# Filler products in the turn that drains a layer, and one gather fewer per layer, in a two-layer graph attention kernel

## The diff under test

In turn 26 of each layer TensorE gets products of the identity with two weight matrices, 128 x 256 in fp32, written to `bZ[0]`, which nobody reads any more: one after the work of group 0, two after group 1, five, three, two and one after groups 2 to 5, fourteen in all. Ahead of the first stands a wait until all groups' `fT` (layer 2) or `h1` (layer 1) are made. The last tile is not gathered in either layer; the wait of `z_sum` for that group's gathers asks for 16 less. TensorE then transposes and multiplies what an earlier chunk left in that part of `xsrc`; its edges are padding.

```diff
@@ -23,7 +23,10 @@
 NB = 121
 LEAD = 56
 TAIL = 256
+FILL = {0: 1, 1: 2, 2: 5, 3: 3, 4: 2, 5: 1}
 SORTED = "dst lies in [0, N], its padding at N"
+TILES = -(-E // P)
+SHORT = NT - TILES
 
 
 class Layer:
@@ -508,7 +511,8 @@
                         if again:
                             pool.wait_ge(L.num_made, (c - XB) * GC + g + 1)
                             pool.sem_inc(pool_passed, 1)
-                        for i in range(g * TG, g * TG + TG):
+                        ends = isinstance(c, int) and c == CH - 1 and g == GC - 1
+                        for i in range(g * TG, g * TG + TG - (SHORT if ends else 0)):
                             pool.indirect_dma_start(
                                 xsrc[b][:, i, 0:width], None, table,
                                 bass.IndirectOffsetOnAxis(ap=idx_slot[b][:, i:i + 1], axis=0)
@@ -718,7 +722,10 @@
                         mm(bZ[s][:, :], ni, xsT[s][:, :], start=False, stop=False)
                     else:
                         uses = rounds + (L.uses_before[b] + 1)
-                        pe.wait_ge(L.gathered[b][g], uses * (16 * TG))
+                        short = 0
+                        if b == (CH - 1) % XB and g == GC - 1:
+                            short = SHORT * (L.n - 1 + (isinstance(c, int) and c == CH - 1))
+                        pe.wait_ge(L.gathered[b][g], uses * (16 * TG) - 16 * short)
                         for i in range(TG):
                             mm(bZ[s][:, i * P:i * P + P], xsrc[b][:, g * TG + i, P:2 * P], ident[:, :],
                                       start=False, stop=False, is_transpose=True, skip_group_check=True)
@@ -809,7 +816,12 @@
                                   start=True, stop=True)
                     last.then_inc(L.proj_made, 1)
 
+                def keep_busy(count):
+                    for _ in range(count):
+                        mm(bZ[0][:, 0:2 * P], ident[:, :], wts[:, 0:2, :], start=True, stop=True)
+
                 def turn(c, b, rounds, front, soft):
+                    fill = FILL if isinstance(c, int) and c == CH else {}
                     for g in range(GC):
                         n = c * GC + g
                         if front:
@@ -840,6 +852,10 @@
                             partial(c - 2 if late else c - 1, (g - LAG) % GC, (b - (2 if late else 1)) % XB)
                         if soft and g == 3:
                             row_to_cols(c - 1, 5, SCD, sumC, sumD)
+                        if g in fill:
+                            if g == 0:
+                                pe.wait_ge(L.f_made if L.h1_out is None else L.h1_made, NG)
+                            keep_busy(fill[g])
 
                 if L.n == 1:
                     transposed_rows(0)
```

## What the kernel has to compute

```python
def _egat_conv(x, e, src, dst, W_ni, W_nj, W_fij, W_node, attn):
    f = (x @ W_ni.T)[src] + (x @ W_nj.T)[dst] + e @ W_fij.T
    f = jax.nn.leaky_relu(f, negative_slope=0.2)
    score = f @ attn
    a = softmax of score over the edges of one dst     # written out with segment_max and segment_sum
    h = x @ W_node.T
    h_out = jax.ops.segment_sum(h[src] * a[:, None], dst, num_segments=N)
    return (h_out, f)

h0, h1 = _egat_conv(x, e, src, dst, W1_..., attn1)
h0 = relu(h0) + x
h1 = relu(h1) + e
h0b, _ = _egat_conv(h0, h1, src, dst, W2_..., attn2)
return layernorm(x + h0b + x)
```

## The kernel as it stood

| | |
|---|---|
| median of 3 runs | 2198.85 us (2197.93 to 2201.05) |
| the profiled execution | 2200.26 us, its span 2198.5 us |
| busy, share of the span | PE 84%, PEld 56%, DVE 68%, ACT 19%, POOL 73% |
| mean granted clock of TensorE | 0.925 of the full clock |
| drain of layer 1: last scores begin, last row sums added | 1063.24 us, 1095.20 us |
| first gather of layer 2 | 1102.98 us |
| drain of layer 2: last scores begin, last row sums added | 2158.51 us, 2189.41 us |

### Its profile

How to read it: one execution, slowest core, us unless ns; L and a number is a source line. 1 busy time by engine, 2 the same in 40 slices (tenths; PEclk the granted TensorE clock), 3 DMA queues, 4 the chain that set the end, 5 groups by cost and what they waited for, 6 DMA issues and landing times.

```text
span 2198.5 us, 43084 instructions
## 1 busy us (share of the span) xinstructions
PE 1836.5 (84%) x10640; PEld 1242.0 (56%) x10640; DVE 1498.0 (68%) x5518; ACT 421.6 (19%) x844; POOL 1594.9 (73%) x1673
## 2 busy tenths in 40 slices
PE   5699999889888888888868788888888888888887
PEld 3366666556555555655734555555555555555555
DVE  6587888777777777777635666666666666666665
ACT  2221121111111111111111112212222122121121
POOL 7777777777777777777177777777777777777770
PEclk9898999998999999999679999999999999999996
DMA  9898998888888888888356676666666666666661
GB/s 315 257 271 268 279 291 275 265 250 259 258 253 244 262 256 254 255 254 259 114 170 194 191 200 196 194 198 197 191 198 196 193 197 195 199 195 198 197 187 32
DMA packets 349639, 486.89 MB, mean 221 GB/s; under 512 B 114316, under 2 KB 215220, under 8 KB 349550
## 3 DMA queue, kind: packets, MB, share of 16 engines
q1 hardware_dynamic: 236515, 248.47, 37.4%
q0 software_dynamic: 78848, 214.02, 33.8%
q10 hardware_dynamic: 34203, 23.55, 3.6%
HBM read 407.95 MB, written 81.38 MB: 223 GB/s over the span
## 4 chain that ended last, share of the span: by engine, by line
POOL 54%; issue 18%; PE 17%; DMA 4%; DVE 4%; ACTq 1%; POOLq 1%; ACT 0%; DVEq 0%; SPq 0%
POOL xsrc L512 54%; PE pair L754 5%; PE bSC L743 4%; PE pair L715 3%; PE pair L723 2%; DMA xsrc<-h_table,idx_slot 2%; DMA proj<-xsrc 1%; DMA xsrc<-x_table,idx_slot 1%; PE pair L727 1%; ACTq L547 1%; PE pair L718 1%; PE bX L808 1%; DVE amat L1039 1%; DVE h L1155 0%; PE bXT L788 0%
## 5 line engine op out<-in xcount | busy, mean ns | idle before, releaser
L512 POOL DMA_INDIRECT xsrc<-h_table,idx_slot x832 | 794.3, 955 | 299.9 <-issue 250.8
L512 POOL DMA_INDIRECT xsrc<-x_table,idx_slot x768 | 734.4, 956 | 234.1 <-issue 229.2
L618 ACT ACTIVATE zc<-pair 128x512 f32<-128x512 f32 x416 | 248.4, 597 | 1588.0 <-PE pair L727 1580.9
L723 PEld LDWEIGHTS pair<-ident,xsrc 128*128 128x128 f32 x1600 | 195.6, 150 | 541.7 <-DMA xsrc<-h_table,idx_slot 303.7
L715 PE MATMUL pair<-edge_in,wts 128*128 128x512 f32 x832 | 486.2, 668 | 17.9 <-DMA window<-proj 17.9
L723 PE MATMUL pair<-ident,xsrc 128*128 128x128 f32 x1600 | 274.5, 298 | 244.8 <-DMA xsrc<-h_table,idx_slot 164.4
L743 PE MATMUL bSC<-fT,attn_at 128*32 128x128 f32 x3328 | 475.0, 289 | 0.2 <-DVE fT L1152 0.2
L1152 DVE TENSOR_TENSOR fT<-pair,zc 128x512 f32<-128x512 f32 x416 | 285.4, 686 | 270.3 <-ACT zc L618 268.8
L754 PEld LDWEIGHTS pair<-amat,xsrc 128*128 128x128 f32 x3328 | 435.2, 202 | 58.9 <-issue 48.8
L754 PE MATMUL pair<-amat,xsrc 128*128 128x42 f32 x3328 | 466.4, 294 | 0.2
L743 PEld LDWEIGHTS bSC<-fT,attn_at 128*32 128x32 f32 x3328 | 347.8, 115 | 108.9 <-issue 94.1
(11 more groups left out here) (146 smaller groups left out, 1273.0 us busy)
## 6 DMA issues: line engine op xcount, KB each, us to landing
edge_in<-eT SPq DMA_DIRECT2D x208, 256.0 KB
rel_bc<-relrow_g SPq DMA_DIRECT2D x416, 128.0 KB
h1T<-h SPq DMA_DIRECT2D x208, 256.0 KB
edge_in<-h1T SPq DMA_DIRECT2D x208, 256.0 KB
window<-proj SPq DMA_DIRECT2D x416, 32.0 KB
xsrc<-h_table,idx_slot POOLq DMA_INDIRECT x832
xsrc<-x_table,idx_slot POOLq DMA_INDIRECT x768
hx<-xT SPq DMA_DIRECT2D x48, 121.0 KB
```

The lines of the kernel that those rows point to most:

```text
L512: pool.indirect_dma_start(xsrc[b][:, i, 0:width], None, table, bass.IndirectOffsetOnAxis(ap=idx_slot[b][:, i:i + 1], axis=0)).then_inc(L.g ...
L618: nc.scalar.mul(zc[s][:, :], bZ[s][:, :], SLOPE).then_inc(L.z_scaled, 1)
L723: mm(bZ[s][:, i * P:i * P + P], xsrc[b][:, g * TG + i, P:2 * P], ident[:, :], start=False, stop=False, is_transpose=True, skip_group_check ...
```

## On the chip

The kernel now needs 0.51% less time.

The changed kernel takes 2188.72 us (median of 7 runs, 2184.99 to 2194.70) where the kernel before, run beside it, takes 2200.14 us (7 runs, 2197.47 to 2201.47). The ratio is 0.9949, its 95% interval 0.9933 to 0.9964: faster by 0.4 to 0.7%. The forecast was 2189.8 us in a range of 2185 to 2196.

A forecast was written before the change was run, and what follows sets the result against it. GpSimd's successive gathers took over half the span, and TensorE at half clock bounded the drains' ends. 2200.26 - 4.2 - 3.1 - 1.25 - 1.57 = 2190.1 and 2198.85 - 9.35 = 2189.5 gave a forecast of 2189.8 us, range 2185 to 2196.

The forecast's parts named there:

- drain of layer 1: End of layer 1: fillers hold the full clock until behind the slab, saving 4.2 us, or 5.3 without the later fall.
- drain of layer 2: End of layer 2: fillers hold the full clock until behind the slab, saving 3.1 us, or 4.1 without the later fall.
- wait of the last transposes: Layer 2's last group: with one gather left out, TensorE's wait of 2.39 us shrinks by 1.25 us.
- fall of the clock ahead of the last scores: Layer 2, behind that wait: the clock should hold, giving 1.57 us where an execution has this fall; half counted, 0.8.
- 1.1 for the fall: Layer 1's drain: clock falls some 5 us behind the slab's products, so the last two partials run at 1.69 us.
- the step of 1.15: Layer 1's drain: time taken for each of eight partials at the full clock, 1.02 us plus some hand-over.
- with two buffers part of each hand-over will show: Both drains: TensorE and VectorE run nearly level, so each partial takes 1.15 (layer 1) or 1.20 us (layer 2).
- The clock holds to the end: Rival, both drains: partials cannot lift the clock but keep it, through the last slabs: 2184.8 us; chance 10%.
- The clock falls earlier: Rival: clock falls inside one drain's turn, or right behind the slab in both, costing 4 to 5 us: about 2194; 20%.
- Late fillers: Rival: fillers run at half clock and overrun their waits, 5.3 us per layer on the path: about 2207 us; 5%.

The follow-up runs named there:

- the kernel that holds the clock to the end: The change plus one filler before the second small transposes and one behind each layer's last seven partials (160 columns layer 1, 256 layer 2): 2183.65 us, ratio 0.9922.
- the second profile: A second trace, from running the change again unaltered; that rerun took 2188.59 us (6 runs), ratio 0.9944 to the kernel before.
- the fillers alone: The change with its fourteen fillers per layer, but the last tile gathered again: 2192.19 us, ratio 0.9974 to the kernel before.
- the gather alone: The change without any fillers, the last tile still not gathered: 2196.03 us, ratio 0.9987 to the kernel before.
- half the fillers: The change with seven wide fillers per layer in place of fourteen: 2199.24 us, ratio 0.9994 to the kernel before.
- the narrow fillers: The change with 23 fillers of 42 columns in place of 14 of 256: 2202.58 us, ratio 1.0015 to the kernel before.
- the one more filler: The change plus one 256-column filler between the partial of group 6 of chunk 24 and the small transposes: 2188.11 us, ratio 0.9944.

## Afterwards

### Why the prediction was right, and where its terms were off

**The mechanism held.** The clock stood through the softmax of both drains, the fillers cost next to nothing in the waits, the clock fell behind the slab's products, and layer 1's gain reached the end. The runs showed each of these apart: no gain in the drains without fillers, none of layer 1's without layer 1's fillers, and the price of the fall by taking it away. The sizes:

| term | predicted | measured in the traces |
|---|---|---|
| drain of layer 1 | 4.2 (5.3 at the full clock) | 5.9 (6.4 at the full clock) |
| drain of layer 2 | 3.1 (4.1 at the full clock) | 2.15 (3.8 at the full clock) |
| wait of the last transposes | 1.25 | 1.7 |
| fall of the clock ahead of the last scores | 0.8, half of 1.57 | 1.6 |
| store in front of layer 2 | not predicted | -2.0 in this execution, -0.1 in the other |

"At the full clock" is the kernel that holds the clock to the end, with one and seven more fillers in each drain to pay for. The sum of the terms was 9.35 us; the medians fell by 11.4 and, when the change was run again, 12.5.

That the forecast lies 1.1 us from the median is in part luck. The gain was 2.1 us larger than its sum, but it came off a median that was 1.3 us higher than the one the forecast was taken from (2200.14 and 2198.85). And the errors of the terms have both signs: layer 1 +1.7, layer 2 -0.95, the wait +0.45, the fall +0.8, the store -2.0.

**Layer 1 was sized too low, in two places.** From the first partial of chunk 25 to the last partial's end it took 16.82 us before; it took 11.38 (1073.62 to 1085.00), where the prediction had 11.5 and 1.1 for the fall, 12.6. The fall came later than I put it, 5.9 us behind the slab's products and not about 5, so that the last two partials took 2.90 us together and not 3.38. That place is not fixed: it was 5.7 us behind the products in the second profile, but 4.1 in the fillers alone, with a drain of 26.8 us. TensorE's timeline of the changed kernel from the slab to the end of layer 1's drain:

```profile
1076.57 1.03 PE L815 MATMUL bX<-wts,hx 128*121 128x256 f32 x4
1077.43 1.88 PE L761 MATMUL pair<-amat,xsrc 128*128 128x42 f32 x16
1079.74 5.25 PE L761 MATMUL pair<-amat,xsrc 128*128 128x42 f32 x32 [0.44 <-DVE amat L1051]
```

The two partials right behind the slab take 0.94 us each, below the 1.02 of the earlier trace rows and the step of 1.15 that I took for all eight; the hand-over to VectorE shows once, as a wait of 0.44. And 0.5 us more came ahead of that first partial, from 14.74 to 14.24, where I had set nothing: I let VectorE pace the whole turn, but the kernel before was already at half from 1069.0, and TensorE's own steps between VectorE's were longer by it. One step went the other way. The prediction took its waits from layer 2, where the first `row_to_cols` waits 1.40 us. In layer 1 it waited half as long, as there is no slab of statistics in between, and two fillers of 0.86 us don't fit. First the kernel before, then the change, where no wait is left and the step comes 2.09 us behind the one ahead in place of 1.93:

```profile
1067.67 0.16 PE L769 MATMUL bSM<-ident,rowC 1*32 1x1 f32 x1 [0.70 <-DVE rowD L982]
...
1063.98 0.17 PE L776 MATMUL bSM<-ident,rowC 1*32 1x1 f32 x1
```

So these two fillers were 0.16 us late, a cost that the prediction put at nothing.

**Layer 2 was sized too high.** The same stretch took 15.11 us before and 13.34 now (2161.62 to 2174.96), for a predicted 12.05. The chain of waits of the changed kernel, which answers to the earlier trace rows:

```profile
2164.77 1.90 PE pair L761 x16
...
2167.67 0.41 DVE stats L1110 x2
2168.22 0.26 DVE mv L1114 x2
```

Between the two partials behind the slab and the last three the chain leaves TensorE and runs through VectorE, which does the slab's row statistics (0.41 + 0.26) between two matrices. That is the second wait. The first has another cause: at the start of turn 27 VectorE's queue loads the first node of each of the turn's groups (L1074), which no busy time counts, and adds no sums until it has them.

```profile
L1074 DVEq TENSOR_LOAD <-group_row x1: 1400/1400/1400, 2165.2 to 2165.2; - x1
```

The kernel before has the same load in the same place, 1.40 us long in both layers. In the change it gives the waits of 1.07 us here and 0.44 in layer 1, where the chain has 1.09 us of it. This is the step "with two buffers part of each hand-over will show" that failed: I took the hand-over from VectorE's busy time and spread it evenly, 1.20 for each partial, but it comes in one place, right behind the slab, as waits of 1.07 and 0.80 us. And it comes there just where the clock was to fall: it fell 3.9 us behind the slab's products, and three partials instead of two ran at half, at 1.78 each (5.35 for the three) and not 1.69. In the second profile it fell 3.1 us behind them and four ran at half, without the second wait; the drain was as long, 28.8 us.

**The gather was sized too low.** The wait shrank by 1.72 us in the profile of the change, and by all of 2.39 in its second one, not 1.25. The rest is the landing: the last gather landed 4.28 us after its issue before, 3.88 in the change and 3.77 in the gather alone, but 4.39 with the fillers alone, where the padding tile is gathered. Why it lands earlier was not tried. The dip of the clock behind it, counted half, was there in the profile of before and in no other. The prediction tied it to the length of the wait; the waits agree (2.39 us with it, 1.54 and less without), but no run varied the wait alone, so that stays argued.

**The rivals.** *The clock holds to the end* had the right price and the wrong condition: 2184.8 predicted, 2183.65 measured once there was a filler behind each of the last seven partials. Partials alone did not hold it. *The clock falls earlier* did not show in either profile of the change, but half the fillers show that the turn can lose it, and that it costs all of the gain. *Late fillers* came true in the narrow fillers, not in the change.

**What stays open.** The change's seven times spread over 9.7 us, those of before over 4.0, and the fillers alone have seven times from 2189.5 to 2193.0 and four from 2196.9 to 2199.0. A fall inside layer 1's turn in some executions would be of that size (32.7 us of drain with half the fillers less 26.1 is 6.6), but no trace caught one, and the one more filler did not settle it.

### What to carry to other kernels

Look at the granted clock of a drain, not only at who waits for whom: where a stretch of waits is followed by a chain of TensorE alone, products that nobody reads can pay if they fit into the waits, and here they were worth 8 us of 2200 in the drains and, with the tail filled too, about 12 (6.4 and 3.8 in the drains, 1.6 and 0.6 behind them). Size them to fill the waits whole, and make them wide, because here half as many or narrow ones gave nothing and cost their own time at half the clock. Check each layer's own waits: those of one did not hold for the other. Then follow the filled stretch to its end: here the clock was lost again behind the last fillers, where VectorE, with a load of its queue and the slab's statistics, made TensorE wait among narrow products.

### What the runs showed of the hardware that I had not expected

**Busy is not enough.** TensorE busy for 32.04 of 32.50 us with 42-column products, each behind a weight load, stayed at 0.50; in the fastest kernel 2.00 busy of 6.10 us behind a drain of wide fillers still stood at 1.00.

**A store that takes twice as long.** Layer 1's last rows go out in a DMA that layer 2's first gather waits for the earlier trace rows. In the chain of waits it takes 2.16 us in the kernel before, but in the profiled execution of the change

```profile
1090.19 4.16 DMA h_table<-nrows
```

and in that of the fillers alone 4.10; in the second profile of the change it is 2.26 again. The DMA queues of the first one, from 1.7 us after the store's issue (queue, kind, packets, MB, share of 16 engines):

```profile
q8 instruction: 1, 0.02, 5.8%
q10 hardware_dynamic: 13, 0.01, 1.7%
```

For 1.4 us there is one packet of 16 KB on the queue that loads instructions, and of the store next to nothing; its last packets end at 1093.77. In the kernel before, from its store's issue to 1101.8, the same queue has 270 packets, 0.26 MB: the store's packets go out without a break, and the load begins at 1101.81, when they are through. All twelve traces have such a load, 1.7 to 2.7 us behind the store's issue. In ten the store takes 2.16 to 2.56 us. In the two slow ones its last packets, five and three of 1 KB, start only where the load's packet ends (1093.2 and 1098.6), one behind the other. So a code load that gets ahead of the store's last packets seems to cost 2 us in front of a whole layer. That it comes early is not enough: with the fillers in layer 1 alone it began 1.77 us behind the issue, ahead of the store's last packet, and the store took 2.17. No run moved the load on purpose, so the cause stays argued.
